# Expert stage of a mixture-of-experts layer: the down product's bias row added by VectorE instead of multiplied in by TensorE

**Profile.** The page is one execution under the profiler, slowest core; times in us unless marked ns, Lnnn a source line. Parts: engine busy times, 40 slices in busy tenths (PEclk is TensorE's granted clock), DMA queues, the critical chain, the costliest instruction groups (busy, mean ns, idle before and its releaser), DMA issues.

```text
span 2162.9 us, 39169 instructions
## 1 busy us (share of the span) xinstructions
PE 2035.6 (94%) x11638; PEld 1630.2 (75%) x11638; DVE 1580.6 (73%) x4427; ACT 1436.2 (66%) x3761; POOL 1281.9 (59%) x1450
## 2 busy tenths in 40 slices
PE   7899999999999999899998999999999999979995
PEld 6677776778787777678886787877778788758884
DVE  7877777686868686758776778677786867837777
ACT  5777777686868685834454878777677766635445
POOL 4664566575757565636435657777676776625532
PEclk8999999999999999999999999999999999989998
DMA  4334404131312110425541443151322211155548
GB/s 141 137 139 131 146 30 84 34 79 40 77 42 74 45 45 15 178 65 142 118 154 54 137 127 103 35 115 53 98 60 88 75 44 52 45 217 116 144 132 273
DMA packets 95844, 210.00 MB, mean 97 GB/s; under 512 B 16788, under 2 KB 53172, under 8 KB 94744
## 3 DMA queue, kind: packets, MB, share of 16 engines
q1 hardware_dynamic: 78584, 172.03, 28.2%
q0 software_dynamic: 17056, 35.48, 4.7%
HBM read 150.70 MB, written 123.90 MB: 127 GB/s over the span
## 4 chain that ended last, share of the span: by engine, by line
PE 71%; DVE 12%; DMA 6%; issue 4%; ACT 3%; POOL 3%; SPq 1%; another core or an unknown queue 0%; POOLq 0%; DVEq 0%; ACTq 0%
PE bank L677 5%; PE bank L699 5%; PE bank L659 5%; PE bank L2379 5%; PE bank L1609 4%; PE bank L644 3%; PE bank L645 3%; PE bank L2353 3%; PE bank L2355 3%; PE bank L2354 3%; PE bank L1594 2%; PE bank L1510 2%; PE bank L1512 2%; PE bank L1511 2%; PE bank L590 2%
## 5 line engine op out<-in xcount | busy, mean ns | idle before, releaser
L1210 POOL TENSOR_TENSOR P<-P,rc 128x128 f32<-128x128 f32 (+3 forms) x512 | 354.1, 721 | 290.3 <-DVE rc L1010 286.8
L1002 DVE CUSTOM_DVE_ANT_0 P<-bank,tab 128x512 f32<-128x512 f32 (+3 forms) x512 | 244.2, 490 | 110.7 <-PE bank L645 104.4
L827 ACT ACTIVATE P<-P,mn 128x128 f32<-128x128 f32 (+3 forms) x512 | 281.7, 552 | 36.0 <-DVE mn L1002 32.4
L2658 POOL DMA_INDIRECT yD<-Yf,place x142 | 143.5, 1011 | 234.3 <-ACT Yf L2457 217.9
L838 ACT COPY PT<-bank 128x512 f32<-128x512 f32 (+1 forms) x384 | 193.8, 516 | 113.0 <-PE bank L659 103.2
L2111 POOL TENSOR_TENSOR rf<-rp 128x512 f32<-128x512 f32 x128 | 163.8, 1282 | 128.4 <-DVE rp L1938 127.9
L659 PE MATMUL bank<-cst,P 128*128 128x128 f32 x1280 | 208.7, 278 | 17.9 <-POOL P L1210 11.5
L2122 POOL TENSOR_TENSOR q<-rf,q 128x512 fp32r<-128x512 f32 x128 | 162.7, 1294 | 81.1 <-ACT q L1734 80.5
L644 PE MATMUL bank<-q 128*128 128x512 f32 (+3 forms) x512 | 185.3, 373 | 23.1 <-DVE mn L1002 15.8
L659 PEld LDWEIGHTS bank<-cst,P 128*128 128x128 f32 x1280 | 153.1, 141 | 45.9 <-POOL P L1210 15.3
L978 DVE TENSOR_TENSOR q<-bank,q 64x512 fp32r<-64x512 f32 x256 | 175.7, 686 | 7.3 <-ACT q L818 1.3
(11 more groups left out here) (272 smaller groups left out, 6047.2 us busy)
## 6 DMA issues: line engine op xcount, KB each, us to landing
hS<-in_c_rope SPq DMA_DIRECT2D x128, 512.0 KB
Gf<-hS SPq DMA_DIRECT2D x142, 128.0 KB
yg<-yD SPq DMA_DIRECT2D x14, 512.0 KB, 5.4
X<-in_x SPq DMA_DIRECT2D x8, 512.0 KB, 5.2
stage<-in_w SPq DMA_DIRECT2D x8, 512.0 KB, 3.8
w1hD<-W1A SPq DMA_DIRECT2D x8, 512.0 KB
w1lD<-stage SPq DMA_DIRECT2D x8, 512.0 KB
rD<-xn SPq DMA_DIRECT2D x8, 512.0 KB, 3.1
```

What stands on the lines that cost most here:

```text
L827: i = e.activation(ps, ps, ACT.Exp, bias=mn[:, pb, t:t + 1], scale=-1.0, accum_out=rs[:, pb, t:t + 1])
L1002: e.tensor_tensor_reduce(out=P[:, pb, OFF[t]:OFF[t] + w], in0=score(h, t), in1=tab[:, 512 - w:512], scale=-SLOPES[h % 16], scalar=3e38, op ...
L1210: i = e.tensor_tensor(ps, ps, rc[:, h % 3, t:t + 1].broadcast_to([128, w]), ALU.mult)
```

**Starting point.**

| | us |
|---|---|
| median of 3 runs | 2164.68 (2158.85 to 2167.82) |
| the profiled execution: time | 2164.99 |
| its span | 2162.9 |
| TensorE / VectorE / ScalarE / GpSimd busy over the span | 94% / 73% / 66% / 59% |
| expert stages | about 926 to 1145 and 1920 to 2141 |
| a stretch of 40 us in the first (1020 to 1060): TensorE / VectorE / ScalarE busy | 40.00 / 31.34 / 20.03 |
| a stretch of 40 us in the second (2060 to 2100), the same | 40.00 / 28.75 / 19.06 |
| bias product L2377, one, as recorded (142 in all) | 0.365 |
| ScalarE's copy L2457, one (142 in all) | 0.373 |
| register load from a table on the DMA-issuing engine, L353, one: load + register operations | 0.27 + 0.15 |
| a load of 512 KB (`X<-in_x`), issue to landing | 5.2 |

**Reference program.**

```python
h = x * jax.lax.rsqrt(jnp.mean(x * x, axis=-1, keepdims=True) + eps) * norm_w
flat = h.reshape(-1, D)
logits = flat @ gate_w.T + gate_b
vals, idx = jax.lax.top_k(logits, K)
wts = jax.nn.softmax(vals, axis=-1)
t1 = jnp.einsum('td,efd->tef', flat, mlp1_w) + mlp1_b
act = _swiglu(t1, LIMIT)
y = jnp.einsum('tei,edi->ted', act, mlp2_w) + mlp2_b
sel = jnp.take_along_axis(y, idx[:, :, None], axis=1)
out = jnp.sum(sel * wts[:, :, None], axis=1).reshape(x.shape)
```

**Modification.** From the fifth tile of each expert stage (a = 4 on, 67 tiles in each), `down` leaves out the product that puts the expert's bias row into the bank; the first matmul of the down product starts the accumulation. ScalarE no longer copies the bank out for these tiles. VectorE does it in `y_sum`: it reads the tile's expert number from `etab` into a register, waits for the down product, and writes bank plus bias row into Y. It comes at the head of VectorE's turn `a+1`, ahead of `x_low`. The bias rows of all experts are loaded, repeated on all 128 partitions (1 MB), once in each expert stage, by the queue that loads the tiles, behind the load of tile 8. Tiles 0 to 3 stay as they were.

```diff
+        with ExitStack() as raw:
+            B2 = sb("B2", [128, E, D], F32, raw)
...
@@ down(a), TensorE
-                            e.wait_ge(d_br, 32 * ph + 32)
+                            e.wait_ge(d_br, 48 * ph + 32)
                         e.wait_ge(a_at, T0 + a + 1)
                         if a:
                             e.wait_ge(a_y, T0 + a)
                         ex = bass.ds(chosen_expert[a], 1)
-                        e.matmul(o, on[:, a:a + 1].broadcast_to([128, 128]), BR[:], start=True, stop=False)
+                        if a < 4:
+                            e.matmul(o, on[:, a:a + 1].broadcast_to([128, 128]), BR[:], start=True, stop=False)
                         for kc in range(2):
-                            i = e.matmul(o, AT[:, k, kc], W2[:, ex, kc].rearrange("p x n -> p (x n)"), start=False,
-                                         stop=kc == 1)
+                            i = e.matmul(o, AT[:, k, kc], W2[:, ex, kc].rearrange("p x n -> p (x n)"),
+                                         start=a > 3 and kc == 0, stop=kc == 1)
...
@@ scalar
                     for a in range(NS):
-                        if a:
+                        if 0 < a < 5:
                             y_copy(a - 1)
...
-                    y_copy(NS - 1)
...
@@ vector
+                    def y_sum(a):
+                        if a == L1:
+                            e.wait_ge(r_et, 2 * ph + 2)
+                        ex = bass.ds(e.value_load(etab[0:1, a:a + 1], min_val=0, max_val=E - 1), 1)
+                        e.wait_ge(f_dn, T0 + a + 1)
+                        if a == 4:
+                            e.wait_ge(d_br, 48 * ph + 48)
+                        e.wait_ge(d_y[a % 4], 16 * (ph * ((NS + 3 - a % 4) // 4) + a // 4))
+                        e.tensor_tensor(Y[:, a % 4], bank[4][:, 0:D], B2[:, ex].rearrange("p x n -> p (x n)"),
+                                        ALU.add).then_inc(a_y, 1)
...
                     for a in range(NS):
+                        if a > 4:
+                            y_sum(a - 1)
                         if a + 4 < NS:
                             x_low(a + 4)
...
+                    y_sum(NS - 1)
...
@@ sync
                     for a in range(4, NS):
                         load(e, ph, q, a)
+                        if a == 8:
+                            e.wait_ge(q.m_y, 2 * NB)
+                            b2 = T["mlp_b"].rearrange("p n -> (p n)")[E * 512:E * 768]
+                            e.dma_start(B2[:].rearrange("p x n -> p (x n)"), b2.partition_broadcast(128)).then_inc(d_br, 16)
```

**After the run.** Change in run time: +1.1%.

The kernel became slower: 2188.81 us (2184.28 to 2191.30) against 2165.19 us (2158.85 to 2168.47), 8 runs each; ratio 1.0109, 95% interval 1.0095 to 1.0123.

What follows compares the result with a forecast made beforehand. The prediction took TensorE to bound the expert stages: 2164.7 us, minus 16 us for the bias product, plus 8 us for VectorE's overrun, gave 2157 us, with a range of 2145 to 2181 us.

Steps and rivals of the forecast that it cites:

- What bounds the stage before, and what the product is worth: Expert stages: TensorE bounds the kernel, and the bias product holds it up 0.12 us a tile, 16 us at most.
- What the sum costs on VectorE: VectorE, each stage: sum plus mostly hidden register load, 0.35 to 0.5 us a tile, 23 to 33 us a stage.
- took back 8 us: Full turns: VectorE's overrun reaches TensorE through the next down product, 3 to 6 us a stage, less in the second.
- 33.4 - 8 = 25 us: First stage: VectorE's idle time of 33.4 us in 185 us, of which 8 us vanish with the shorter tiles.
- counter-case: VectorE stands through the whole load and sets the pace, near 2190 us; slower by over 0.5% got 0.28.
- the overrun: Turns with a split or routing work: VectorE runs over and delays TensorE, 3 to 6 us a stage; quiet turns fit.
- Relief of ScalarE: ScalarE's 0.37 us copy goes, but the engine is half idle and the copy off the path: worth nothing by itself.
- The load of the bias table: Expert stages: the 1 MB should land before the fifth tile is summed, as 512 KB take 5.2 us.

**Why the prediction was wrong.**

The forecast was 2157 us, a small gain; the kernel took 2188.8 us, 1.09% more than before and outside the range of 2145 to 2181 us.

In what follows a turn is the time of one tile in the pipeline, a quiet turn one in which VectorE has no other work than the tiles'; `act_end` is VectorE's product that ends a tile's activation, the last instruction ahead of the sum. Times of turns are read from the traces, both expert stages added where nothing else is said.

**Main cause.** The sum that VectorE took over needs the tile's expert number in a register, and that register load stands in VectorE's in-order queue where in most turns only one short instruction covers it. With the row fixed in the program, so that load and address are gone, the kernel took 2163.5 us, 1.0004 of the kernel before (0.9992 to 1.0016) instead of 1.0109. With the load kept and only the address gone it was 1.0107 (1.0090 to 1.0123). So the load is worth a full per cent, some 22 us over 134 tiles. Making the address is worth nothing that the times show; as a quiet turn shows 0.11 us for it and the turns of the trace without it are 7.7 us shorter, while the intervals leave room for about 5 us, its share stays open.

**What bounds the stage before, and what the product is worth: right, size perhaps a bit high.** The prediction said that TensorE sets the pace and that the bias product holds it up by 0.12 us a tile, 16 us in all. With the product left out and nothing in its place the kernel took 12.2 us less (ratio 0.9937, 0.9913 to 0.9960, which holds 16 us too), and quiet turns fell from 2.81 to 2.69 us. The missing 4 us are for the most part in turns that don't run at TensorE's pace: turns 40 to 45, where TensorE waits for a table that a DMA fetches (0.5 us with the product, 2.1 us without it), take 30.8 us with the product and 31.1 us without it, and turns 60 to 70 give back 0.9 us (53.7 to 52.8) instead of 2.4 us.

**What the sum costs on VectorE: this step failed.** The prediction put sum and load together at 0.35 to 0.5 us a tile, as the load would hide behind the instruction under way, and took back 8 us for both stages. By its own numbers VectorE had 33.4 - 8 = 25 us left in a stage, less than the 33 us at the upper end of that estimate. Measured in quiet turns, the sum lets the next instruction start after 0.34 us, and the load with its address puts another 0.49 us in front (0.83 us from `act_end` to the sum, 0.34 us with the row fixed). Together that is 0.83 us where the load is quick and uncovered. Over the first stage it is less, as the load is hidden in some turns: VectorE stands idle 23.0 us in 49 waits ahead of the sum (955 to 1150 us), and with 67 x 0.34 us for the sums that makes 46 us, 0.68 us a tile, against 33.4 us that VectorE waited for other engines before. Of these, 2.9 us are left, so 30.5 us took up part of the 46 us, and the other 15 us had to lengthen the stage; turns 5 to 70 of it became 15.0 us longer. The load's own rows are 0.31 us for the load, 0.19 us for register operations and 0.02 us for an assertion. With the steps between them and the address they fill the 0.83 us from the start of `act_end` to that of the sum. VectorE's queue stands at the semaphore wait of `act_end` until the instruction ahead has ended, and only then comes to the load, so that `act_end` alone, 0.34 us, is there to cover it: the load's row starts 0.01 us after `act_end` does. The Trainium skill, "Vector Engine (DVE) Microarchitecture Reference", section "Instruction fetch and dispatch (NX sequencer)", says that the semaphore wait is issued before the opcode is read; by that rule nothing behind a wait can be begun early, and the trace agrees. The Trainium skill, "DMA: Bandwidth & Descriptors", section "Latency and other measured facts", gives a `tensor_load` a floor of about 600 ns; here the load itself took 310 ns in the median, 299 ns at the least, and the three rows together 0.52 us, so the measurement decides.

**What follows from it.** The prediction's own counter-case, VectorE standing through the load and becoming the engine that sets the pace, is what happened. That its time of 2190 us was within 2 us is in part luck: its terms, 56 us of work against 33 us of idle time in each of two stages, add up to 46 us and 2211 us; it counted the load as uncovered in every turn. The quickest turns of VectorE are now 2.73 us where TensorE needs 2.69 us, but the quiet turns 26 to 40 of the second stage take 2.84 us in the mean (39.8 us for 14), more than the 2.81 us before, so of the 0.12 us nothing is left. What makes the others longer is for the most part the load: 44 of the 134 took over 0.4 us, up to 0.99 us, instead of 0.31 us, and the sum came later for it (after a load of 0.52 us at 2065.8 us, 1.04 us from `act_end` to the sum). Of the 46 sums that started over 0.87 us behind the instruction ahead, 34 had such a load. Why some loads take longer stays open. Where VectorE has other work as well, turns run over: the routing turns 17 to 26 take 58.8 us instead of 50.6 us, turns 60 to 70 take 63.8 us instead of 53.7 us. Before, VectorE was nearly full in the routing turns too (16.37 of 17 us busy from 1007 to 1024 us), but TensorE kept its 2.81 us a turn through them. There was hardly room for anything more.

**The load by itself isn't the whole cause.** Added to the kernel before at the same place, without the sum, it cost nothing that the times show: 2162.3 us, ratio 1.0002 (0.9984 to 1.0020). There it fell into a wait for ScalarE. It costs a per cent only on a VectorE that the sum has already filled. The two costs don't add: load alone 0, sum alone 0.67 per cent (0.9937 to 1.0004), both 1.72 per cent (0.9937 to 1.0109). The load alone was added to a kernel that still had the bias product, whose turns leave VectorE 0.12 us more; in one without the product it was not tried.

**Splits: right for the sum, wrong for the load.** The prediction looked for the overrun in turns with a split or routing work. In the changed kernel a split turn takes 2.73 us from sum to sum (1054.33 to 1057.06 us), no more than a quiet one: while its instruction of 0.69 us runs, the wait of `act_end` is over, the queue goes on to the load, and the sum then follows `act_end` after 0.34 us. With the row fixed and the load gone, splits do cost: turns 26 to 40 and 45 to 60 take 38.3 and 41.1 us in the first stage, 37.6 and 40.3 us in the second, which has none.

**What the sum costs without the load.** With a fixed row the kernel took 13.5 us more than with the product merely left out, which is why even a free load would only have reached the time before. The prediction had taken back 8 us for sum and load together; the real sum alone took back all that the product gave. Its quiet turns keep their gain (26 to 40: 75.9 us against 78.6 us before), while the routing turns 17 to 26 run over by 2.5 us and turns 60 to 70 by 5.2 us against the kernel before, which is the overrun in full turns that the prediction described, only larger. An extra sum of the same size for which no engine waits cost about half of that (ratio 0.9973 beside 0.9937; the intervals of the two, 0.9962 to 0.9985 and 0.9913 to 0.9960, lie close together, so "half" is rough). The other half comes with the real sum: the next down product waits for it through the one bank, ScalarE's copy is gone, and 1 MB is loaded. Which of these it is was not separated; a second bank for the down product was not tried.

**Relief of ScalarE: not contradicted.** The prediction gave it nothing. In the kernel before, TensorE waited for ScalarE's copy of the down product three times, 1.3 us in all, in turns 5 to 70 of both stages; no run took the copy away alone. The load of the bias table didn't hold up the fifth tile's sum, as predicted: in the changed kernel's first stage that sum follows `act_end` after 0.33 us (961.23 to 961.56 us).

**A better place for the load.** Taken ahead of `act_end`, behind an instruction that `act_end` waits for anyway, the load was covered by 0.2 of its 0.49 us in quiet turns, yet the kernel took 2185.6 us (ratio 1.0110, 1.0093 to 1.0127). In the trace quiet turns gained (26 to 40: 80.0 to 76.6 us) and full ones didn't (5 to 26: 134.2 to 134.9 us); over turns 5 to 70 it is 6.8 us less, which the ratios, with room for about 5 us, don't show. A place behind an instruction on which nothing waits was not tried.

**What to carry to other kernels.**

Before work moves from a full engine to one that "has time", add up the receiver's turn by starts of instructions, the queue's register work included, and compare it with the giver's new turn, for the fullest turns as well as for a quiet one. An operand chosen by a table entry costs a register load on the engine that uses it: here 0.49 us in a quiet turn of VectorE with the address, more than the 0.34 us of the sum itself. It is covered only while instructions that nothing holds back are under way ahead of it, so by the turns with a split it belongs behind a long one, not behind one that has just waited; no run moved it there. A cost that is zero on an engine with slack and one per cent on a full one is tested by adding it in both states, not in one.

**What the runs showed of the hardware that was not expected.**

- A register load with its bounds takes VectorE's queue mostly 0.71 to 0.83 us from the start of the instruction ahead to that of the next, where the instruction ahead had waited on a semaphore: `act_end` to sum is 0.35 us without the load, 0.71 to 0.78 us with it, 0.83 us with the address as well, and 0.75 us instead of 0.46 us pass ahead of `act_end` when the load stands there. Behind a 0.69 us instruction, with no wait left between, it is hidden altogether.
- The load itself is not always equally long: 44 of 134 took over 0.4 us in the changed kernel (median 0.31, longest 0.99 us), 16 of 134 where it stands ahead of `act_end`, 15 of 132 without the sum. The cause stays open.
- The register operations behind the load take 0.19 us on VectorE's queue and 0.15 us on the DMA-issuing engine, and between the small steps of the chain 0.02 to 0.05 us pass each time. The Trainium skill, "Vector Engine (DVE) Microarchitecture Reference", section "Instruction fetch and dispatch (NX sequencer)", says that every instruction of this engine goes through the full dispatch, with no fast path for register work. The rows are in line with it, though no run here tells a fast path from none.
